# A graph network's second layer: other meetings, late block stores, softmax masks in PSUM and a finish in pairs

**Profile.** One profiled execution on the slowest core, in us unless ns is written; L12 is line 12 of the kernel. 1 busy time (PEld: TensorE's weight loads), 2 busy tenths in 40 slices (PEclk: granted clock), 3 DMA queues, 4 the chain that ended last, 5 costly groups with the idle time before them and its releaser, 6 DMA issues. The chain is left out here.

```text
span 3495.8 us, 15683 instructions
## 1 busy us (share of the span) xinstructions
PE 716.8 (21%) x3748; PEld 556.1 (16%) x3749; DVE 1340.9 (38%) x2032; ACT 509.6 (15%) x435; POOL 2223.9 (64%) x2341
## 2 busy tenths in 40 slices
PE   5421200013100000228887820000000430000001
PEld 5310100013000000116676710000000220000001
DVE  7787640113840000185672111242424323444434
ACT  2100141111000000100001101122322311111110
POOL 0177777741777777387676673777777337777772
PEclk8765655555555555559996555555555555555555
DMA  9111231211466758314552124233323132323231
GB/s 315 73 23 14 23 97 31 48 46 25 49 59 60 62 55 66 33 21 106 144 134 62 43 60 86 86 102 101 117 87 102 35 50 69 86 69 86 69 85 35
DMA packets 197614, 254.89 MB, mean 73 GB/s; under 512 B 143627, under 2 KB 151276, under 8 KB 189365
## 3 DMA queue, kind: packets, MB, share of 16 engines
q0 software_dynamic: 74336, 117.21, 17.5%
q1 hardware_dynamic: 65158, 107.56, 10.2%
q10 hardware_dynamic: 58064, 29.51, 7.8%
HBM read 157.23 MB, written 96.90 MB: 73 GB/s over the span
## 5 line engine op out<-in xcount | busy, mean ns | idle before, releaser
L710 POOL DMA_INDIRECT l0g_rows<-in_rec_s,ents x440 | 424.5, 965 | 285.5 <-DVEq L535 151.7
L1132 POOL DMA_INDIRECT ep_rows<-recp,ep_ring_idx x440 | 446.9, 1016 | 182.8 <-issue 131.0
L660 POOL DMA_INDIRECT l1g_rows<-tab,l1g_ring_idx x440 | 422.5, 960 | 139.4 <-issue 131.0
L660 POOL DMA_INDIRECT l3g_rows<-tab,l3g_ring_idx x440 | 415.4, 944 | 139.2 <-issue 131.0
L660 POOL DMA_INDIRECT l2g_rows<-tab,l2g_ring_idx x440 | 415.4, 944 | 139.1 <-issue 131.0
L844 PE MATMUL colsums_nmp<-ident,colsums_nmb 128*64 128x128 f32 x4 | 1.4, 448 | 930.7 <-DVEq L862 930.7
L1243 DVE TENSOR_SCALAR entd<-eo_key 128x440 int32<-128x440 int32 x1 | 0.4, 391 | 442.5 <-DMA eo_key<-keyd 442.5
L1560 PE MATMUL l1a_pa<-l1a_g,l1a_wt 128*128 x1296 | 163.4, 284 | 0.0
L1560 PEld LDWEIGHTS l1a_pa<-l1a_g,l1a_wt 128*128 128x128 f32 x1296 | 153.1, 196 | 23.5 <-issue 23.5
L844 PEld LDWEIGHTS colsums_nmp<-ident,colsums_nmb 128*64 128x64 f32 x4 | 0.6, 204 | 931.2 <-DVEq L862 931.2
L1954 DVE COPY l2g_mix<-l2g_q 128x64 f32<-128x64 f32 x12 | 2.7, 228 | 364.6 <-ACT l2g_mix L1928 364.6
(11 more groups left out here) (535 smaller groups left out, 2600.6 us busy)
## 6 DMA issues: line engine op xcount, KB each, us to landing
l1a_g<-g SPq DMA_DIRECT2D x54, 390.0 KB, 3.3
recp<-front_stage ACTq DMA_DIRECT2D x11, 1320.0 KB, 6.3
rowsd<-ep_rows POOLq DMA_DIRECT2D x10, 1452.0 KB, 6.0
l2g_u<-rowsd SPq DMA_DIRECT2D x10, 1452.0 KB, 6.6
g<-l1g_rows ACTq DMA_DIRECT2D x10, 1430.0 KB, 25.7
sums<-l0s_sums SPq DMA_DIRECT2D x10, 1408.0 KB
sums<-l3g_sums SPq DMA_DIRECT2D x10, 1408.0 KB, 5.0
sums<-l2o_sums SPq DMA_DIRECT2D x9, 1408.0 KB, 5.4
```

The source lines that it names most:

```text
L660: nc.gpsimd.indirect_dma_start(out=ring.rows[:, s, j, :], out_offset=None, in_=table, in_offset=bass.IndirectOffsetOnAxis(ap=ring.idx[:, s ...
L710: nc.gpsimd.indirect_dma_start(out=rows[:, j, :], out_offset=None, in_=K.a["rec_s"], in_offset=bass.IndirectOffsetOnAxis(ap=K.by_src.ent[: ...
L1132: nc.gpsimd.indirect_dma_start(out=ring.rows[:, s, j, :], out_offset=None, in_=K.recp, in_offset=bass.IndirectOffsetOnAxis(ap=ring.idx[:, ...
```

**Old kernel.**

| | before |
|---|---|
| median of 3 runs | 3504.47 us |
| the profiled execution's own time | 3497.49 us |
| its span | 3495.8 us |
| TensorE busy | 716.8 us (21%) |
| VectorE busy | 1340.9 us (38%) |
| ScalarE busy | 509.6 us (15%) |
| GpSimd busy | 2223.9 us (64%) |
| 440 edge gathers (L1132) | 446.9 us busy, 1016 ns each |
| 440 source row gathers of layers 1, 2, 3 (L660) | 960, 944, 944 ns each |
| gathers' idle time between two of them | 131.0 us in each layer, 430 times |

**Task.**

```python
h = jnp.maximum(_layernorm(x), 0.0)
# layer 1
hw = (h @ W).reshape(n, H, DIM)
logits = leaky_relu(a_src[src] + a_dst[dst], 0.2)
e = jnp.exp(logits - segment_max(logits, dst)[dst])
alpha = e / segment_sum(e, dst)[dst]
x = x + segment_sum(hw[src] * alpha[:, :, None], dst).mean(axis=1) + bias
# layer 2, its beginning
h = jnp.maximum(_layernorm(x), 0.0)
msg_in = concatenate([edge_emb, h[senders], h[receivers]], axis=-1)
hidden = silu(msg_in @ W1_msg + b1_msg)
```

**Patch.** Four things are changed. The meetings of the destination sort and of the item list leave ScalarE out (`act_ahead`), and the waits for layer 1's gather move into the softmax (TensorE waits for the last copy, ScalarE for the stores at its end); the gather's ring stays allocated through the softmax. The three masks of the softmax lie in PSUM. In the edge gathers a block's store is issued by GpSimd after ten gathers of the next block. Layer 1's finish, normalisation and layer 2's table become one pipeline over four sets of node tiles: tiles are turned in pairs against a block-diagonal weight tile, and the table is stored in pieces; its weights are loaded and the bias is added during `layer1_spread`.

```diff
@@ Step.__exit__
-            if self.pool_ahead:
+            if self.act_ahead:
+                self.nc.multi_engine_barrier([ET.DVE, ET.PE, ET.SP])
+            elif self.pool_ahead:
                 self.nc.multi_engine_barrier([ET.DVE, ET.Activation, ET.PE, ET.SP])
@@ sort_keys
-        with Step(nc, pool_ahead=not first) as block:
+        with Step(nc, pool_ahead=not first, act_ahead=alone) as block:
@@ edge_gathers
+SETTLE = 10
-            def gather(it, s, first):
+            def gather(it, s, first, between=None):
...
                 for j in range(TB):
+                    if j == SETTLE and between is not None:
+                        store(*between)
                     nc.gpsimd.indirect_dma_start(
...
             gather(0, 0, True)
-            gather(0, 1, True)
-            store(0, 0)
+            gather(0, 1, True, (0, 0))
             with pool.Fori(1, NBLK // RING) as it:
-                gather(it, 0, False)
-                store(it - 1, 1)
-                gather(it, 1, False)
-                store(it, 0)
+                gather(it, 0, False, (it - 1, 1))
+                gather(it, 1, False, (it, 0))
             store(NBLK // RING - 1, 1)
@@ layer1_gather
-                for s in range(RING):
-                    act.wait_ge(stored[s], NBLK // RING * 16)
@@ layer1_softmax
-        mk = ph.sb("mk", [CP, W])
-        mb = ph.sb("mb", [CP, W])
-        mr = ph.sb("mr", [CP, W])
+        mk = ph.ps("mk")[0:CP, :]
+        mb = ph.ps("mb")[0:CP, :]
+        mr = ph.ps("mr")[0:CP, :]
...
             def _(pe):
+                for s in range(RING):
+                    pe.wait_ge(K.l1.kept[s], NBLK // RING)
...
             def _(act):
...
+                for s in range(RING):
+                    act.wait_ge(K.l1.stored[s], NBLK // RING * 16)
@@ layer1_items
-        with Step(nc, True) as block:
+        with Step(nc, act_ahead=True) as block:
@@ layer1_spread
+            @block.sync
+            def _(sp):
+                sp.dma_start(T.bias[:, :], K.a["L1_gnn_bias"].unsqueeze(0).to_broadcast([P, D])).then_inc(T.biased, 16)
...
+                for i in range(2):
+                    sp.dma_start(T.W[i * D:(i + 1) * D, :, i * D:(i + 1) * D],
+                                 K.a["L1_gnn_W"].rearrange("k (h c) -> k h c", h=H)).then_inc(T.loaded, 16)
...
+                v.tensor_tensor(K.x[:, :, :], K.x[:, :, :], T.bias[:, :].unsqueeze(1).to_broadcast([P, NT, D]), ALU.add)
@@ layer1_finish and layer2_tables give way to layer1_tail
+PAIRS = [(2 * i, min(2, NT - 2 * i)) for i in range((NT + 1) // 2)]
+SETS = ((0, 4), (4, 4), (8, 3), (11, 2))
+NS = len(SETS)
+TABS = 3
+def layer1_tail(K, T):
...
+            @block.tensor
+            def _(pe):
+                pe.wait_ge(T.loaded, 64)
+                for t in range(NS + 2):
+                    if t < NS:
+                        p0, n = SETS[t]
+                        for u in range(p0, p0 + n):
+                            w, k = PAIRS[u]
+                            pe.wait_ge(scaled, u + 1)
+                            for i in range(2):
+                                if 2 * u + i >= 2:
+                                    pe.wait_ge(moved, 2 * u + i - 1)
+                                for m in range(4 * i, 4 * i + 4):
+                                    lt = nc.tensor.transpose(pt[i][0:k * D, (m - 4 * i) * P:(m - 4 * i + 1) * P],
+                                                             nrm[:, u % 2, m, 0:k * D], K.ident[:, :])
+                                lt.then_inc(turned, 1)
+                    if 1 <= t <= NS:
...
+                        for lo, hi, rows in ((0, whole, P), (whole, n, D)):
+                            for h in range(H if hi > lo else 0):
+                                lt = nc.tensor.matmul(po[:, lo * P:hi * P], T.W[0:rows, h, :],
+                                                      at[s % 2][0:rows, h, lo:hi].rearrange("c u m s -> c (u m s)"),
+                                                      start=(h == 0), stop=(h == H - 1))
+                        lt.then_inc(headed, 1)
+                    if t >= 2:
...
+                                lt = nc.tensor.transpose(pd[q % 2][0:D, k * P:(k + 1) * P], K.hn[:, w + k, :], K.ident[:, :])
+                            lt.then_inc(turned2, 1)
+                    if 1 <= t <= NS:
...
+                            lt = nc.tensor.transpose(back[:, k * P:(k + 1) * P], ot[:, k * P:(k + 1) * P], K.ident[:, :])
+                        lt.then_inc(returned, 1)
+                    if t >= 2:
...
+                                lt = nc.tensor.matmul(pe_[q % 2][:, k * P:(k + 1) * P], ft[:, q % 2, k * P:(k + 1) * P], T.W2[:, :],
+                                                      start=True, stop=True)
+                            lt.then_inc(second, 1)
```

More of the change, by code:

```diff
@@ L142, in build @@
             ring = Ring(ph, RE, I32)
-            with nc.sbuf_tensor("F", [CP, H, SORT_W], F32) as K.F, \
+            with nc.sbuf_tensor("F", [P, H, SORT_W], F32) as K.F, \
                     nc.sbuf_tensor("item_rel", [P, ITEMS], F32) as K.item_rel, \
                     nc.sbuf_tensor("sel", [P, 4, ITEMS], F32) as K.sel:
-                with nc.sbuf_tensor("atp", [P, J, 2 * H], F32) as K.atp:
+                with nc.sbuf_tensor("atp", [P, J, 2 * H], F32) as K.atp, Phase(K, "l1g") as rows:
+                    K.l1 = SourceRows(rows)
                     layer1_gather(K)
@@ L149, in build @@
                 edge_gathers(K, ph, ring)
-                with nc.sbuf_tensor("acc", [P, ACC_W, D + 1], F32) as K.acc:
+                with nc.sbuf_tensor("acc", [P, ACC_W, D + 1], F32) as K.acc, Phase(K, "l1t") as tail:
+                    T = Layer1Tail(K, tail)
                     with nc.sbuf_tensor("item_ex", [P, H, ITEMS], F32) as K.item_ex:
-                        layer1_spread(K)
+                        layer1_spread(K, T)
                         layer1_sums(K)
-                    layer1_finish(K)
-            layer2_tables(K)
+                    layer1_tail(K, T)
         renew_semaphores(K)
@@ L173, with __init__ @@
 class Step:
-    def __init__(self, nc, pool_ahead=False, meet=True):
-        self.nc, self.pool_ahead, self.meet = nc, pool_ahead, meet
+    def __init__(self, nc, pool_ahead=False, meet=True, act_ahead=False):
+        self.nc, self.pool_ahead, self.meet, self.act_ahead = nc, pool_ahead, meet, act_ahead
     def __enter__(self):
@@ L1199, in _, with __init__, body @@
                 last.then_inc(turned, 1)
+class SourceRows:
+    def __init__(self, ph):
+        self.ring = Ring(ph, R1)
+        self.kept = [ph.sem(f"kept{s}") for s in range(RING)]
+        self.stored = [ph.sem(f"stored{s}") for s in range(RING)]
 def layer1_gather(K):
     nc = K.nc
[L1205 to L1216, removed]
-                    for s in range(RING):
[L1218 to L1221, removed]
-                for s in range(RING):
-                    act.wait_ge(stored[s], NBLK // RING * 16)
-        sort_keys(K, "e", K.a["nodesd"], K.by_dst.key, alone=True)
-        edge_order(K)
-        layer1_items(K)
+    ring, kept, stored = K.l1.ring, K.l1.kept, K.l1.stored
+    with Step(nc, meet=False) as block:
+        @block.gpsimd
+        def _(pool):
+            gather_rounds(nc, pool, ring, K.tab1, K.srct, [(kept, 1), (stored, 16)])
+        @block.scalar
+        def _(act):
+            def body(it, first):
+                for s in range(RING):
+                    act.wait_ge(ring.gathered[s], (it + 1) * TB * 16)
+                    act.dma_start(K.g1[:, block_cols(it, s), :], ring.rows[:, s, :, 0:D + 1]).then_inc(stored[s], 16)
+                    nc.scalar.copy(K.atp[:, block_cols(it, s), :], ring.rows[:, s, :, D + 1:D + 17]).then_inc(kept[s], 1)
+            rounds(act, body)
+    sort_keys(K, "e", K.a["nodesd"], K.by_dst.key, alone=True)
+    edge_order(K)
+    layer1_items(K)
 def edge_order(K):
@@ L1252, in layer1_softmax @@
         A = ph.sb("A", [CP, 2 * H, W])
-        F = K.F
+        F = K.F[0:CP]
         first = ph.sb("first", [P, R1])
-        mk = ph.sb("mk", [CP, W])
-        mb = ph.sb("mb", [CP, W])
-        mr = ph.sb("mr", [CP, W])
+        mk = ph.ps("mk")[0:CP, :]
+        mb = ph.ps("mb")[0:CP, :]
+        mr = ph.ps("mr")[0:CP, :]
         nmb = ph.sb("nmb", [CP, 2, H])
@@ L1481, in _, with layer1_spread @@
                     lt.then_inc(spread, 1)
-def layer1_spread(K):
+def layer1_spread(K, T):
     nc = K.nc
@@ L1491, in layer1_spread @@
         with Step(nc, True) as block:
+            @block.sync
+            def _(sp):
+                sp.dma_start(T.bias[:, :], K.a["L1_gnn_bias"].unsqueeze(0).to_broadcast([P, D])).then_inc(T.biased, 16)
+                sp.dma_start(T.W2[:, :].rearrange("k (i d) -> k i d", i=2),
+                             K.a["L2_gnn_W1_msg"][D:3 * D, :].rearrange("(i k) d -> k i d", i=2)).then_inc(T.loaded, 16)
```

(203 more changed lines are left out.)

**Outcome.** Change in run time: -3.1%.

The changed kernel took 3395.43 us (median of 4 runs, 3394.85 to 3396.26) against 3504.12 us before (median of 4): a ratio of 0.9691, with a 95% interval of 0.9674 to 0.9708. It is 108.7 us faster; 3394 was predicted.

A forecast was written before the change was run, and what follows sets the result against it. The prediction took GpSimd's row gathers, sent one after the other, to bound this part of the kernel. It summed 3504 - 49.5 (start) - 50 - 3 (stores) - 8 (masks) to about 3394 us, range 3378 to 3418.

The forecast's parts named there:

- What bounds the stage: Layer 1's edge-gather stage: GpSimd bounds it, sending 440 row gathers for each layer one after the other.
- the finish: Layer 1's finish and layer 2's table: off the path, ending near 1930 us against about 2000 for GpSimd; not in the sum.
- The earlier start: Before layer 1's edge gathers: list made during the source gather, edge gathers starting at about 1426 us, about 49.5 us saved.
- The late stores: Edge gathers: stores issued ten gathers into the next block remove all 50 us of waits; one fewer final store saves 3.
- The danger that the prediction named: Edge gathers: late stores stall gathers queued behind them and the new finish overruns GpSimd; 3520 us, chance of slower 0.02.
- The masks in PSUM: First block of edge gathers, beside softmax: 5 to 15 us saved if mask operands in SBUF block gathers; 8 in sum.

**Why the prediction was right.**

**The cause.** The kernel became 108.7 us faster (3504.12 to 3395.43 us) because GpSimd, which issues 440 row gathers for each layer one after the other and sets the end of this stage, lost three kinds of idle or blocked time. The measure is the stretch on GpSimd from layer 1's last source row gather to layer 2's first, 742.7 us before the change and 634.2 us after. GpSimd no longer waits for VectorE before the edge gathers (with ScalarE alone put back into the two meetings the stretch was 50.5 us longer), it no longer waits for block stores (with the stores alone put back where they were, 41.0 us longer), and single gathers are no longer held by the softmax's masked operations (with the masks alone back in SBUF, 14.5 us longer). The rewritten finish, the largest part of the diff, is worth 2.4 us there, which is no more than these waits differ between two profiles.

**What bounds the stage: right.** The prediction took GpSimd to be the bound and left the finish out of the sum. Before the change the finish's table was computed 64 us ahead of the last edge gather, and with the old finish put into the changed kernel the time was 3398.75 us, a ratio of 0.9705 to the kernel before, inside the interval of the changed kernel's (0.9674 to 0.9708). The finish itself went from 201 to 81 us on VectorE's timeline (1845.4 to 2046.6 us, then 1809.9 to 1891.1 us), and nearly all of that went into slack. It was forecast to end near 1930 us and ended at 1891. In it TensorE was busy for 154.5 us before, at a granted clock of 0.52 (nearly all of it at the lower of the two levels, 1.2 GHz), and for 56.5 us after, at 0.80; in the 110 us of sums ahead of it the clock was 0.98 and 0.97. The heads' multiplications were 400 of 64x128 at 417 ns and became 80, the largest of 128x512 at 592 ns. How much of the shorter time is the fewer, larger pieces and how much the clock was not taken apart.

**The earlier start: 49.5 us forecast.** From the start of the last source row gather to that of the first edge gather it is 3.3 us in place of 52.7, 49.4 us less, and with ScalarE put back into the meetings the stretch was 50.5 us longer. The mechanism was as told: a meeting that included ScalarE waited for the gather that ScalarE follows. The list is now made from 1014 us on, some 410 us before it is needed. It runs beside the source row gathers and cost them little: 440 of them took 563.5 us from first to last start, before 562.2.

**The late stores: 50 us and 3 us forecast, 41.0 us measured.** This is the term that was sized wrong. The wait for the store went away in full, but under it lay the wait for the index copy that each new block needs, about 0.85 us a block: it was 1.6 us in the whole stage and is 8.4 us now. Also the waits vary: they were 50.2 us before the change and 45.8 us in the run that put them back. Removing a wait uncovers what ran behind it, and a sum by waits should ask what that is. The danger that the prediction named, late stores that stall the gathers queued behind them, did not show: the gather behind the first store took 1.03 us.

**The masks in PSUM: 5 to 15 us forecast, 8 in the sum, 14.5 us measured.** The prediction had one pair of rows, a 4.79 us gather beside a 4.43 us multiplication, and left it as an "if" that the place of the mask was the reason. The run with the masks in SBUF shows that it is: same operation, same length, a gather of 4.99 us in place of 0.94. That gather is 4.05 us of the 14.5; the sum was short because of the scans, where eleven gathers took 1.65 to 1.98 us with the masks in SBUF. The Trainium skill, "SBUF — State Buffer", section "Who interferes with whom", says that a VectorE instruction with two inputs in SBUF contends with a GpSimd instruction that reads SBUF, and that one with at most one SBUF input, outside the 2-port performance modes, does not. The traces agree: 4.79 and 4.99 us with both inputs in SBUF, 0.94 us with one of them in PSUM.

**The errors cancelled.** 110.5 us were forecast and 108.7 came: 12 us too much for the stores, 6.5 us too little for the masks, and 3.4 us too little for the start and the finish, no more than two profiles differ by. That 3394 us lies so near to 3395.43 us is therefore partly luck.

**What to carry to other kernels.**

Find the engine whose instructions run back to back through a stage and read its waits, not its busy share; what other engines save there is slack until that engine is moved. An engine that follows a long transfer should not sit in a meeting whose other members have finished, and a store from a ring buffer belongs some work behind the block that filled it, not right ahead of the block that wants the buffer back. When taking such a wait away, look at what ran under it, and leave the next chain in line enough room (here the old finish, had it stayed, would have ended 7 us after GpSimd's last edge gather).

**What the runs showed of the hardware.**

An indirect gather that GpSimd issues was held until a VectorE operation with both inputs in SBUF had ended. In the six traces 14 gathers began beside such an operation of 4.4 us, and each ended 0.8 us after it; beside the multiplication of the same length with its mask in PSUM, in four traces, every gather took 0.94 or 0.95 us. Two operations of the first kind were left in the softmax by the change, and the gathers beside them still take 4.19 and 4.20 us. VectorE, then GpSimd, after the change:

```profile
1454.14 4.43 DVE L1339 TENSOR_TENSOR l1s_A<-l1s_A 110x4096 f32<-110x4096 f32 x1
1458.64 4.42 DVE L1341 SCALAR_TENSOR_TENSOR l1s_A<-l1s_A 110x4096 f32<-110x4096 f32 x1
```

```profile
1455.19 4.19 POOL L1138 DMA_INDIRECT ep_rows<-recp,ep_ring_idx  x1 [0.30 <-issue]
1459.68 4.20 POOL L1138 DMA_INDIRECT ep_rows<-recp,ep_ring_idx  x1 [0.30 <-issue]
```

If one operand of each could lie in PSUM, some 6.5 us more would be freed by these rows, an estimate that was not tried.

One thing stays open. The bias addition, 1.76 us long with both inputs in SBUF, was moved beside the gathers, right behind a 2.77 us memset, and one gather there takes 4.79 us:

```profile
1524.37 2.77 DVE L1522 MEMSET acc<- 128x3250 f32 x1 [0.62 <-issue]
1527.06 1.76 DVE L1524 TENSOR_TENSOR x<-x,base 128x1600 f32<-128x1600 f32 x1
```

```profile
1523.59 0.94 POOL L1138 DMA_INDIRECT ep_rows<-recp,ep_ring_idx  x1 [0.30 <-issue]
1524.84 4.79 POOL L1138 DMA_INDIRECT ep_rows<-recp,ep_ring_idx  x1 [0.30 <-issue]
1529.94 0.94 POOL L1138 DMA_INDIRECT ep_rows<-recp,ep_ring_idx  x1 [0.30 <-issue]
```

This gather began 2.2 us before the addition did, and it too ended 0.8 us after the addition's end. The three memsets before held none. With the old finish put into the changed kernel the addition does not follow these memsets, and there the last of them held none either:

```profile
1524.89 2.77 DVE L1507 MEMSET acc<- 128x3250 f32 x1 [0.63 <-issue]
```

```profile
1525.43 0.95 POOL L1138 DMA_INDIRECT ep_rows<-recp,ep_ring_idx  x1 [0.30 <-issue]
```

So it is the addition that holds the gather, and not the memset. Why it does so already while the memset before it runs, the traces don't show.
